# Sinkhorn score matmuls in two row strips, and expert gating in the transposed layout

**Profile.** How to read it: one execution, slowest core, us unless ns; L and a number is a source line. 1 busy time by engine, 2 the same in 40 slices (tenths; PEclk the granted TensorE clock), 3 DMA queues, 4 the chain that set the end, 5 groups by cost and what they waited for, 6 DMA issues and landing times. The chain is left out here.

```text
span 4568.3 us, 147566 instructions
## 1 busy us (share of the span) xinstructions
PE 3858.4 (84%) x52329; PEld 2511.1 (55%) x52329; DVE 2552.0 (56%) x5304; ACT 2701.4 (59%) x5348; POOL 2211.2 (48%) x3076
## 2 busy tenths in 40 slices
PE   6888788878877887788778877999989898599999
PEld 3554455445544555455545553777777777344444
DVE  5885488648863886388738872344444443311111
ACT  3776577667766776677667765233333332277777
POOL 3774377427752775277527760233443343333333
PEclk8999899989998999899989998899999999699999
DMA  3331133113311332133213320000000000000000
GB/s 88 97 96 47 57 94 95 53 50 96 96 56 46 96 95 62 40 97 96 65 35 97 96 70 0 2 2 2 2 2 2 2 2 2 1 5 9 5 9 9
DMA packets 240553, 214.72 MB, mean 47 GB/s; under 512 B 41328, under 2 KB 239600, under 8 KB 240112
## 3 DMA queue, kind: packets, MB, share of 16 engines
q1 hardware_dynamic: 240240, 210.20, 16.0%
HBM read 105.26 MB, written 104.86 MB: 46 GB/s over the span
## 5 line engine op out<-in xcount | busy, mean ns | idle before, releaser
L374 DVE TENSOR_REDUCE mx<-score 128x4 bf16<-128x512 f32 x1536 | 1053.6, 686 | 307.7 <-PE score L621 281.9
L518 ACT ACTIVATE prob<-score 128x512 f32<-128x512 f32 x768 | 453.9, 591 | 232.0 <-PE score L639 221.5
L656 PE MATMUL attended<-prob,v 128*32 128x128 f32 x12288 | 495.5, 279 | 95.7 <-ACT out_t L535 91.9
L469 POOL TENSOR_TENSOR rstd<-var,minus_half 128x4 f32<-128x4 f32 x384 | 395.1, 1029 | 370.7 <-DVE var L395 370.7
L384 DVE TENSOR_TENSOR biased<-score,bias 128x512 f32<-128x512 f32 x768 | 522.9, 681 | 0.7
L633 PE MATMUL score<-neg_ident,mx 128*128 128x128 bf16 x6144 | 485.3, 223 | 3.1 <-DVE mx L374 3.1
L521 ACT ACTIVATE prob<-biased 128x512 f32<-128x512 f32 x768 | 478.5, 623 | 0.0
L639 PE MATMUL score<-bias,ident 128*128 128x512 f16 x1536 | 465.2, 385 | 0.0
L656 PEld LDWEIGHTS attended<-prob,v 128*32 128x32 f32 x12288 | 292.0, 109 | 229.4 <-ACT out_t L535 134.7
L621 PE MATMUL score<-right,left 32*128 32x128 f16 x6144 | 308.2, 220 | 129.5 <-ACT prob L518 104.8
L633 PEld LDWEIGHTS score<-neg_ident,mx 128*128 128x128 bf16 x6144 | 350.6, 99 | 87.3 <-DVE mx L374 7.4
(11 more groups left out here) (265 smaller groups left out, 7791.9 us busy)
## 6 DMA issues: line engine op xcount, KB each, us to landing
q_image<-qt SPq DMA_DIRECT2D x768, 128.0 KB
left<-q_image SPq DMA_DIRECT2D x384, 128.0 KB, 2.1
right<-q_image SPq DMA_DIRECT2D x384, 128.0 KB, 2.2
out<-x_sb SPq DMA_DIRECT2D x8, 512.0 KB, 3.8
wcur<-mlp SPq DMA_DIRECT2D x6, 194.5 KB, 3.9
moe_w_sb<-moe_w SPq DMA_DIRECT2D x1, 1024.0 KB, 6.4
bias<-c_bias SPq DMA_DIRECT2D x2, 256.0 KB, 3.0
moe_w_sb<-moe_w SPq DMA_DIRECT2D x1, 512.0 KB, 6.2
```

Of the source, the lines that this page charges most:

```text
L374: e.tensor_reduce(mx[:, h % SBANKS, :], score_ps[h % SBANKS][:].rearrange("p (b t) -> p b t", t=S), AX.X, ALU.max).then_inc(s.maxed, 1)
L469: e.tensor_tensor(rstd[:], var[:], c.minus_half[:, 0:GB], ALU.pow).then_inc(rooted, 1)
L518: e.activation(prob[:, 2 * pair + 1, :], score_ps[(2 * pair + 1) % SBANKS][:], ACT.Exp, scale=SCALE).then_inc(s.exped, 1)
L656: mm = e.matmul(out_ps[QROWS * j:QROWS * (j + 1), b * S:(b + 1) * S], c.v[:, parity, b * H + h, :], prob[:, h, b * S:(b + 1) * S], start=T ...
```

**Timings so far.**

| What | Value |
|---|---|
| measured time, median | 4568.56 us |
| the profiled execution's own time, its span | 4570.36 us, 4568.3 us |
| granted TensorE clock, mean of the span | 0.948 |
| TensorE busy in 3000 to 3300 us and 3300 to 3600 us (Sinkhorn) | 275.93 us and 272.60 us, clock 0.97 and 0.95 |
| TensorE busy in 4200 to 4500 us (experts) | 300.00 us, clock 1.00 |
| ScalarE, VectorE, GpSimd busy in 4200 to 4500 us | 231.84, 56.83, 96.94 us |
| experts: expert output matmuls, first and last start | 3987.3, 4560.6 us |
| experts: Gelu on 128x512, two a step | 683 ns each in the mean (1.26 us for two in a step) |
| experts: copy with bias (ScalarE), gating (VectorE), add (GpSimd) | 473, 425, 729 ns each |
| Sinkhorn: shift, four bf16 matmuls of 128 columns, one strip of 128 rows | 0.22 us (3302.15 to 3302.37 us) |
| Sinkhorn: power on GpSimd, 128x32, twice a set | 5427 ns each |
| load of 1024 KB into SBUF, issue to landing | 6.4 us |

**Reference program.**

```python
h = tok_tower(x)                       # six layers: attention with 8 heads, then an MLP
h = h + sinkhorn_attention(layernorm(h))
h = h + experts(layernorm(h))

def sinkhorn_attention(x):             # 4 heads of 16 features, every sequence by itself
    mixed = (1 - g) * scores + g * quantum      # scores, their transpose, and q q^T, mixed per head
    la = mixed / tau
    for _ in range(5):
        la = la - logsumexp(la, axis=-1)
        la = la - logsumexp(la, axis=-2)
    la = la - 0.5 * (logsumexp(la, axis=-1) + logsumexp(la, axis=-2))
    return (exp(la) @ v) @ W_proj + b_proj

def experts(x):                        # 8 experts, all computed, the best two weighted
    p = softmax(x @ Wr + br); weights = top-2 of p, divided by their sum
    xe = layernorm(x) * ln_g[e] + ln_b[e]
    y[e] = gelu(xe @ W1[e] + b1[e]) @ W2[e] + b2[e]
    return sum of weights[e] * y[e]
```

**Patch.** The Sinkhorn weights are laid out so that the odd sequences' heads sit two strips further on. A unit's matmuls then alternate between the even sequences in strip h and the odd ones in strip h + 2 (mod 4), and these write two different PSUM banks; each bank holds two sequences of the scores and two of their transposes. The shift along rows becomes two matmuls of 256 columns where it was one of 512. In the experts the routing gates are transposed once (eight transposes), written to DRAM, and read back for each group, broadcast over 64 partitions, as 16 rows of 128 gates (two reads of 512 KB a group, two groups ahead). VectorE adds the bias and gates an expert's output in one operation straight from PSUM in the transposed layout, GpSimd adds up the experts there, and the sum is transposed back once a group and added to the result by VectorE. ScalarE's copy with bias and the transposes of each expert are gone. Four pairs of semaphores become one each.

```diff
+        unit_ps = ps("units", [P, 2, 2, BANK])
+        pair_rows = lambda n, m, ji: unit_ps[:, n % 2, m, 2 * ji * S:2 * (ji + 1) * S]
+        both_rows = lambda n, ji: unit_ps[:, n % 2, :, 2 * ji * S:2 * (ji + 1) * S].rearrange("p m (i t) -> p m i t", t=S)
...
-                        e.tensor_copy(o[:, :, 0, :], lo)
-                        e.tensor_copy(o[:, :, 1, :], hi)
+                        for first in (0, 2):
+                            strips = slice((first + 2 * par) % 4, (first + 2 * par) % 4 + 2)
+                            e.tensor_copy(o[:, strips, 0, :], lo[:, first:first + 2])
+                            e.tensor_copy(o[:, strips, 1, :], hi[:, first:first + 2])
...
# scores of a unit, TensorE
-                        rws = slice(QROWS * (n // 2), QROWS * (n // 2 + 1))
-                        ij, ji = bank[2 * (n % 2)], bank[2 * (n % 2) + 1]
-                        for i in range(4):
-                            b = 4 * (n % 2) + i
-                            at = slice((b // 2) * S, (b // 2 + 1) * S)
-                            e.matmul(ij[:, i * S:(i + 1) * S], ut[rws, b % 2, at], mt[rws, b % 2, at],
-                                     start=i == 0, stop=False, skip_group_check=True)
-                            mm = e.matmul(ji[:, i * S:(i + 1) * S], mt[rws, b % 2, at], ut[rws, b % 2, at],
-                                          start=i == 0, stop=False, skip_group_check=True)
-                        mm.then_inc(s.scored, 1)
+                        h, half = n // 2, n % 2
+                        for ji in range(2):
+                            for i in range(2):
+                                for m in range(2):
+                                    strip = (h + 2 * m) % 4
+                                    rws = slice(QROWS * strip, QROWS * (strip + 1))
+                                    at = slice((2 * half + i) * S, (2 * half + i + 1) * S)
+                                    one, other = (mt, ut) if ji else (ut, mt)
+                                    mm = e.matmul(pair_rows(n, m, ji)[:, i * S:(i + 1) * S], one[rws, m, at],
+                                                  other[rws, m, at], start=ji == 0 and i == 0, stop=False,
+                                                  skip_group_check=True)
+                                    if ji and i:
+                                        mm.then_inc(s.scored, 1)
...
# shift of a unit, TensorE
-                        e.matmul(along[:], c.neg_ident[:], bcast(m[:, n % 2], S), start=False, stop=False,
-                                 skip_group_check=True)
+                        for m in range(2):
+                            e.matmul(pair_rows(n, m, along), c.neg_ident[:], bcast(peaks[:, n % 2, m], S),
+                                     start=False, stop=False, skip_group_check=True)
...
# experts, SyncE
+                e.wait_ge(s.gates_copied, 2)
+                for n in range(2):
+                    half = GATE_TILES // 2
+                    e.dma_start(gates_dram[n * half * P:(n + 1) * half * P].rearrange("(k r) t -> r k t", r=P),
+                                gates_t[:, n * half:(n + 1) * half]).then_inc(s.stored, 16)
+                e.wait_ge(s.stored, 32)
+                def read_gates(g, par):
+                    for q in range(2):
+                        e.dma_start(
+                            gate_rows[q * D:(q + 1) * D, par].rearrange("p a x t -> p (a x t)"),
+                            gates_dram[ds((g * 2 + q) * (NPAIR2 * EXPERTS), NPAIR2 * EXPERTS)].rearrange(
+                                "r t -> (r t)").partition_broadcast(D)).then_inc(gates_read[par], 16)
...
# experts, TensorE: the transposes of every expert become those of every group
-                        for q in range(NPAIR2):
-                            mm = e.transpose(bank[6 + par][:, q * S:(q + 1) * S], y_t[:, par, q * S:(q + 1) * S],
-                                             c.ident[:])
-                        mm.then_inc(s.y_back, 1)
+                    if now and now[1] == 2 and not (static(now[0]) and now[0] == 0):
+                        back(now[0] - 1, 1 - now[2])
...
# experts, ScalarE
-                        e.activation(y_t[:, par, :], bank[4 + par][:, 0:NPAIR2 * S], ACT.Identity,
-                                     bias=bias[:, x, HALVES:HALVES + 1]).then_inc(s.y_copied, 1)
...
# experts, VectorE
-                        e.tensor_tensor(gated[:, par, :].rearrange("p (b d) -> p b d", d=D),
-                                        bank[6 + par][:, 0:GC].rearrange("p (b d) -> p b d", d=D),
-                                        bcast(gate, D), ALU.mult).then_inc(s.gated, 1)
+                        out = total[:, par] if x == 0 else gated[:, x % 2]
+                        e.scalar_tensor_tensor(out.rearrange("p (a t) -> p a t", t=S),
+                                               bank[4 + x % 2][:, 0:HALF].rearrange("p (a t) -> p a t", t=S),
+                                               bias[:, x, HALVES:HALVES + 1], gate_rows[:, par, :, x, :],
+                                               ALU.add, ALU.mult).then_inc(s.gated, 1)
...
# experts, GpSimd
-                        e.tensor_tensor(group(c.x, g), group(c.x, g),
-                                        gated[:, par, :].rearrange("p (b d) -> p b d", d=D),
-                                        ALU.add).then_inc(s.summed, 1)
+                        e.tensor_tensor(total[:, par], total[:, par], gated[:, x % 2], ALU.add).then_inc(s.added, 1)
```

More of the change, by code:

```diff
@@ L41 @@
 STORE = 16
+GATE_TILES = B * EXPERTS // P
 BANK = 512
@@ L800, in sinkhorn @@
         valb = sb("valb", [P, SB, AH, QROWS])
-        rmax, cmax = (sb(n, [P, 2, 4], BF16) for n in ("rmax", "cmax"))
+        rmax, cmax = (sb(n, [P, 2, 2, 2], BF16) for n in ("rmax", "cmax"))
         half_xt = lambda n: c.xt[:, n * (SPAIRS * S):(n + 1) * (SPAIRS * S)].rearrange(
@@ L820, in sinkhorn @@
         stage = att_t
-        bank = [ps(f"bank{i}", [P, BANK]) for i in range(8)]
+        unit_ps = ps("units", [P, 2, 2, BANK])
+        bank = [unit_ps[:, i // 2, i % 2] for i in range(4)] + [ps(f"bank{i}", [P, BANK]) for i in range(4, 8)]
+        pair_rows = lambda n, m, ji: unit_ps[:, n % 2, m, 2 * ji * S:2 * (ji + 1) * S]
+        both_rows = lambda n, ji: unit_ps[:, n % 2, :, 2 * ji * S:2 * (ji + 1) * S].rearrange("p m (i t) -> p m i t", t=S)
         names = ("const", "coef", "mixed", "trig", "sig", "wready", "zset", "ut_ps", "ut", "val_ps", "val",
@@ L827, in sinkhorn @@
                  "e_copied")
-        names += tuple(n + "_" + t for t in "faxe" for n in ("total", "mean", "xc", "sq", "sqtotal", "var", "rstd", "z"))
+        names += tuple(n + "_" + t for t in "faxe" for n in ("mean", "xc", "sq", "sqtotal", "var", "rstd", "z"))
         sems = {n: sem("a_" + n) for n in names}
@@ L839, in sinkhorn @@
         per_set["routed"] = ROUTE_STEPS
+        for t in "faxe":
+            per_set["mean_" + t] = 2
         G = lambda k: k + LEAD
@@ L1008, in exp @@
                             e.wait_ge(s.out_ps, G(k - 1))
-                        for m, t in enumerate((k_ij, k_ji)):
-                            ins = e.activation(t[parity][:, h, 4 * half:4 * half + 4, :].rearrange("p b t -> p (b t)"),
-                                               bank[2 * (n % 2) + m][:], ACT.Exp)
+                        for ji, t in enumerate((k_ij, k_ji)):
+                            ins = e.activation(t[parity][:, h, 4 * half:4 * half + 4, :].rearrange(
+                                "p (i m) t -> p m i t", m=2), both_rows(n, ji), ACT.Exp)
                         ins.then_inc(s.exped, 1)
@@ L1076, in _, with largest @@
             def _(e):
-                def largest(k, n, ready, b, out, done):
+                def largest(k, n, ready, ji, out, done):
                     if live(k) and 0 <= n < UNITS:
-                        e.wait_ge(ready, G(k) * UNITS + n + 1)
-                        e.tensor_reduce(out[:, n % 2], bank[b + 2 * (n % 2)][:].rearrange("p (b t) -> p b t", t=S),
-                                        AX.X, ALU.max).then_inc(done, 1)
+                        e.wait_ge(ready, (G(k) * UNITS + n + 1) * (2 if ready is s.scored else 1))
+                        e.tensor_reduce(out[:, n % 2], both_rows(n, ji), AX.X, ALU.max).then_inc(done, 1)
                 def average(t, k, source):
@@ L1085, in average @@
                         m = small[t]
-                        e.tensor_reduce(m["total"][:], source, AX.X, ALU.add).then_inc(sems["total_" + t], 1)
-                        e.wait_ge(sems["total_" + t], G(k) + 1)
+                        e.tensor_reduce(m["total"][:], source, AX.X, ALU.add).then_inc(sems["mean_" + t], 1)
+                        e.wait_ge(sems["mean_" + t], G(k) * 2 + 1)
                         e.tensor_scalar(m["mean"][:], m["total"][:], -1.0 / D, None, ALU.mult).then_inc(sems["mean_" + t], 1)
-                        e.wait_ge(sems["mean_" + t], G(k) + 1)
```

(157 more changed lines are left out.)

24 lines of the change are left out of this document (7 added, 17 removed).

**After the run.** Run time went down by 3.6%.

The changed kernel takes 4406.05 us (median of two runs, 4404.2 and 4407.89), 0.9639 of the time before, with a 95% interval of 0.9619 to 0.9658. The profiled execution took 4407.89 us, its span is 4406.1 us, and the mean granted clock is 0.95 (0.948 before). The time lies inside the predicted range and the gain of 162 us on the predicted side; the predicted 4440 us was 34 us too high.

The account below looks back on a forecast made before the run. The prediction took TensorE to bound both changed stages and summed 4569 - 75 (Sinkhorn) - 60 (experts' transposes) + 5 (gates' preparation) = 4439 us, predicted as 4440 us, range 4390 to 4500.

Parts of the forecast that it names:

- TensorE sets the time of both stages: Sinkhorn and experts: TensorE bounds both changed stages, 91 to 97% busy in Sinkhorn and without a gap in the experts.
- 0.7 us a unit: Sinkhorn scores: alternating two strips and banks cuts a unit from about 1.98 us to 1.2 to 1.3 us.
- 1.3-fold gain: Tower's alternating f16 scores, 40 ns an instruction against 55 ns for the one-strip bf16 shift: lower bound for Sinkhorn's gain.
- the prediction had 90: Sinkhorn: 8 units in each of 16 sets, 128 x 0.7 = 90 us gained before waits are taken off.
- The waits that appear instead: Sinkhorn: 15 us taken off the gain, above all for GpSimd's power chain ahead of the weighted values.
- 0.27 us of transposes: Experts: two transposes per 2.25 us step, made once in eight steps instead; 256 x 0.27 x 7/8 = 60 us go.
- 5 were allowed: Experts' preparation: 5 us added for gates through DRAM, eight more transposes and first reads, beside VectorE's weight preparation.
- the merged semaphores give nothing: Merged semaphores: no gain expected.
- The way to the other side: Experts: broadcast reads taking 22 us instead of 6.4 make 32 groups last 704 us, not 575; kernel near 4625 us.
- the 75 us for Sinkhorn: Sinkhorn's net gain: 90 us from 128 units less 15 us for new waits.
- the 55 us for the experts: Experts' net gain: 60 us from transposes made once in eight steps, less 5 us added for the gates' preparation.

**Why the prediction was right, and which terms were off.**

**The main cause.** Most of the gain comes from Sinkhorn's score matmuls running in two 32-row strips of the array at once. A unit (one head of four sequences, 16 instructions) took 1.98 us in one strip and 1.09 us in two. With the unit put back into one strip, and two banks and the new order kept, it took 1.98 us again, and the kernel was 106 us slower (4514.23 us). The Sinkhorn part alone brought 110 us of the 165. The Trainium skill, "TensorEngine Tiling (Array Packing)", Key Properties, says that different tiles can execute LdWeights and Matmul in parallel; the trace agrees (1.98 to 1.09 us). The prediction had this mechanism right, and also that TensorE sets the time of both stages; its share of busy time in Sinkhorn is 92 and 91% by the two rows in the table of the kernel before, though, not "91 to 97%" (0.97 is a granted clock there).

**The size of that gain was put too low.** The prediction took 0.7 us a unit, because it read only a 1.3-fold gain in the tower's alternating f16 scores: 40 ns an instruction against 55 ns in another run of matmuls. That step failed. The 40 ns were 0.32 us divided by eight, and the 0.32 us hold some 0.1 us of passage out of the strips, while the 55 ns were taken from the middle of a run. Inside, the tower's instructions run at twice that rate: they start in pairs, at 1000.23, 1000.29, 1000.35 and 1000.40 us, so two take 0.055 us, and it is 0.15 us from the last pair to the next matmul. Narrow windows of the timeline before show it:

```profile
1000.35 0.27 PE L621 MATMUL score<-right,left 32*128 32x128 f16 x4
1000.40 0.22 PE L621 MATMUL score<-right,left 32*128 32x128 f16 x2
```

The f32 scores do the same. In the one-strip unit of the kernel before, the pairs of instructions start 0.22 us apart, but the first and the last pair take 0.32 us each (from 3303.52 to 3303.84 us, and from 3305.18 to 3305.50 us):

```profile
3303.84 0.38 PE L1233 MATMUL a_bank<-a_ut,a_mt 32*128 32x128 f32 x2
...
3304.07 0.38 PE L1231 MATMUL a_bank<-a_mt,a_ut 32*128 32x128 f32 x2
...
3305.18 0.38 PE L1233 MATMUL a_bank<-a_ut,a_mt 32*128 32x128 f32 x2
```

That is 0.2 us that does not overlap: 16 x 0.112 + 0.2 = 1.99 us. Half of the first term and the same 0.2 us make 1.10 us, and 1.09 was measured. Inside, the overlap is twofold; 0.89 us are saved, and 128 units make 114 us where the prediction had 90. The Trainium skill, "TensorEngine Tiling (Array Packing)", Key Properties, has a rule for such a passage: changing the tiling mode drains the engine. The rows agree in that 0.1 us is lost at either end; that the drain is what takes it, no run shows by itself.

**The clock was not in the sum.** In the fill, where eight units run without sums between them, the stage got 17.0 us shorter (45.7 to 28.7 us), and 8 x 0.89 explains 7.1. Before the change the granted clock there was 0.66 in the mean, between the levels 2.4 and 1.2 GHz, with TensorE busy for 41.13 of 45 us; after it was 1.00, with 21.17 of 28 us busy. With one strip put back the fill took 49.4 us at 0.59, and the clock was at 0.50, the lower level, from 2860 to 2890 us. About 10 us of the gain are therefore the clock, and more if the units gave less than 7.1 here, where TensorE was not busy throughout after the change; 0.34 of 45 us, some 15 us, is about the most that it can be. The clock had fallen while one-strip matmuls followed each other. With alternating strips it stayed at 1.00 in three traces and was 0.94 in a fourth, that of the Sinkhorn part alone. With the two strips one after the other it was 0.74. The busy share alone would have pointed the other way.

**The waits that appear instead: nearly right in size, wrong in place.** The prediction took off 15 us, above all for GpSimd's power chain. In the steady part, from the first to the last copy of sums, 120 units x 0.89 would be 107 us, and 86.6 us came: 20 us were lost, at a clock of 0.97 before and after. But TensorE's wait for GpSimd's values did not grow (4.2 to 3.8 us). It was VectorE: the wait for the factors of the column sums, behind the experts' routing in slot 0 of a set's 11, rose by 12.3 us, and that for the row maxima by 15.2 us, while idle time that the profile puts down to no other engine fell by 9.8 us. The row maxima stand behind other work of VectorE: in one slot of the changed kernel they start at 3306.34 us, after layer-norm operations and the attention's output that follow each other from 3304.15 us on. With the routing moved to slot 10 the kernel took 4389.02 us, 18 us less, the wait for the factors was gone, and only then did the wait for GpSimd rise, to 15.9 us. The waits gave back just 7.4 us (19.5 less the 12.1 by which GpSimd's grew). TensorE's busy time in the steady part fell by 21.0 us for almost the same number of matmuls, and its clock rose from 0.97 to 0.99: behind the routing, after a wait of 1.76 us, 64 matmuls had taken 3.17 us, and they took 1.96 us without the wait. So more came back through the clock than through the waits. The row maxima's wait was not tried.

**The experts were right.** The prediction took 0.27 us of transposes out of seven steps in eight, 60 us. A step fell from 2.25 to 1.98 us and the stretch by 59.0 us, and with the experts' part alone the kernel was 57.5 us faster. TensorE still has no gap; Gelu needs 1.27 us of the step. The preparation cost 1.6 us, where 5 were allowed. That the merged semaphores give nothing was not tried: both runs of one part had them.

**The way to the other side did not come.** The prediction saw one way to a slower kernel: that the broadcast reads of the gates take 22 us a group. A 512 KB read of gates landed in 6.2 us, and a group lasts about 16 us, so the two reads of a group are there in time.

Summed up: the 75 us for Sinkhorn should have been 104 (24 us more by the unit's size, about 10 more by the clock, 5 less by the waits), and the 55 us for the experts (60 less 5 for the gates' preparation) 57 to 58. Both lie on the same side; with 1 us from the untouched stretches and the roundings they are the 34 us by which the time was under the forecast. The clock's 10 us were not foreseen, so that part of the gain was luck; without it the time would have been about 4416 us, still within the stated 4390 to 4500.

**What to carry to other kernels.**

When small matmuls sit in one 32-row strip, see whether independent ones can be laid into other strips and other banks, next to each other in program order: here that halved everything but 0.2 us of passage. Read rates from start to start in the middle of a run, and price its two ends by themselves; dividing a short run by its count mixes the two. When the bounding engine gets faster, look in each slot for the in-order engine whose side work will now end last: here waits, above all for VectorE, took back 20 us, and moving one chain of small operations returned 18. Compare the granted clock as well as the waits when such a chain is moved: more came back through the clock than through the waits.

**What the runs showed of the hardware.**

- Two strips overlapped even when their instructions stood apart: with eight instructions of one strip before eight of the other, the second strip's first started at 3304.50 us, while the next one of the first strip, which the program has earlier, started only at 3304.61, and two more after it. A unit took 1.64 us, neither 1.98 nor 1.09. The Trainium skill, "TensorE: Matmul & The Clock Gate", The mechanism (Part 3), holds that matmuls start and end in strict program order; these start records differ, and 1.64 us for the unit, where one strip takes 1.98, agrees with an overlap.
- The granted clock can fall with TensorE busy: 0.66 with 41.13 of 45 us busy in one strip, 1.00 with 21.17 of 28 us busy in two, and 0.50 from 2860 to 2890 us, with 28.71 of 30 us busy, in the run with one strip put back. Two strips one after the other had 0.74.
- Around a wait of TensorE more can be lost than its length: behind a wait of 1.76 us, 64 matmuls took 3.17 us, and 1.96 us in the run where the wait was gone. Over the steady part of that run TensorE's busy time was 21.0 us lower at a granted clock of 0.99 where it had been 0.97. That the waits are what made the clock fall was read from these two traces together and not tried otherwise.
- Whether the 0.112 us of an f32 instruction in one strip are a weight load and a matmul in turn, or the matmul alone, these runs do not tell.
